# Two block ends without GpSimd's drain in a kernel of convolution, mixture of experts and recurrence

## The edit

Both blocks are opened with `no_gpsimd_drain=True`.

```diff
@@ -1229,7 +1229,7 @@
                     eng.wait_ge(sent[u], (n - u) * (2 * G * 16 // AHEAD))
                     eng.sem_inc(pace, 1)
 
-            with nc.Block() as block:
+            with nc.Block(no_gpsimd_drain=True) as block:
                 @block.sync
                 def _(sp):
                     lin.load(sp)
```

## The program it belongs to

```python
x = x + _L0_conv_ref(_ln_c(x), ...)      # pair products over protein and compound, gated
t = _to_tokens(x)                        # 16384 tokens
t = t + _L0_ffn_ref(_ln_t(t), ...)       # 8 experts, the best 2 of each token
x = x + _L1_conv_ref(_ln_c(x), ...)      # as the first, with masks
t = t + _L1_ffn_ref(_ln_t(t), ...)       # a gated recurrence along 64 steps

# _L0_ffn_ref
probs = jax.nn.softmax(xt @ Wr + br, axis=-1)
top_p, top_idx = jax.lax.top_k(probs, 2)
weights = top_p / top_p.sum(axis=-1, keepdims=True)
h = jax.nn.gelu(jnp.einsum('end,edh->enh', xe, W1) + b1[:, None, :], approximate=False)
y = jnp.einsum('enh,ehd->end', h, W2) + b2[:, None, :]
out = (weights[:, :, None] * sel).sum(axis=1)    # sel: y of the two chosen experts
```

## Baseline

| | |
|---|---|
| median of 3 runs | 2257.28 us (2257.18 to 2268.9) |
| span of the profiled execution | 2257.4 us; the page has no other time for it |
| projection and pair sums of the first step (to the barrier of L130) | 0 to 508.8 us |
| dispatch, block of L1232 | 508.8 to 904.9 us |
| experts, block of L1525 | 904.9 to 1417.6 us |
| recycle, L129 and L130 | 1417.6 to 1418.7 us |
| second convolution, blocks of L473 to L992 | 1418.7 to 1842.9 us |
| recurrence, block of L1964 | 1842.9 to 2224.9 us |
| last sums and stores, block of L2030 | 2224.9 to 2257.4 us |

### Profiler output for the unedited kernel

One profiled execution on the slowest core, in us unless ns is written; L12 is line 12 of the kernel. 1 busy time (PEld: TensorE's weight loads), 2 busy tenths in 40 slices (PEclk: granted clock), 3 DMA queues, 4 the chain that ended last, 5 costly groups with the idle time before them and its releaser, 6 DMA issues. The chain is left out here.

```text
span 2257.4 us, 48343 instructions
## 1 busy us (share of the span) xinstructions
PE 1756.7 (78%) x11055; PEld 1507.4 (67%) x11055; DVE 1461.8 (65%) x6046; ACT 1255.3 (56%) x3198; POOL 1186.0 (53%) x1844
## 2 busy tenths in 40 slices
PE   6967798885755540899999997477866579999995
PEld 5957688883534340899999997355864357878884
DVE  6965898976875640444444443698338977777776
ACT  5765989964543310565665664344446656665554
POOL 5855777740677776355555556688546520002220
PEclk9988999995555555999999999688986779999998
DMA  4021444422222153222222220784862100000004
GB/s 155 0 76 49 123 122 121 119 70 67 84 76 76 53 154 69 82 78 75 76 76 75 74 78 29 221 225 116 142 128 61 51 1 0 0 0 0 0 0 150
DMA packets 247581, 177.99 MB, mean 79 GB/s; under 512 B 93415, under 2 KB 213541, under 8 KB 247468
## 3 DMA queue, kind: packets, MB, share of 16 engines
q1 hardware_dynamic: 230060, 142.71, 23.6%
q0 software_dynamic: 17408, 34.00, 4.5%
HBM read 123.76 MB, written 54.97 MB: 79 GB/s over the span
## 5 line engine op out<-in xcount | busy, mean ns | idle before, releaser
L1597 POOL DMA_INDIRECT choices<-y,small x288 | 286.1, 993 | 225.4 <-ACT y L1627 155.2
L1279 POOL DMA_INDIRECT sorted_tokens<-work x256 | 249.6, 975 | 138.0 <-issue 77.4
L1660 PEld LDWEIGHTS banks<-w,hidden 128*128 128x128 f32 x2304 | 268.1, 192 | 5.5
L1660 PE MATMUL banks<-w,hidden 128*128 128x128 f32 x2304 | 268.5, 275 | 0.0
L1710 PEld LDWEIGHTS banks<-small 128*128 128x128 f32 x1536 | 192.8, 191 | 62.7 <-issue 32.4
L1710 PE MATMUL banks<-small 128*128 128x128 f32 x1536 | 225.2, 283 | 12.1 <-ACT small L1744 8.6
L1791 POOL COPY work_again<-small 128x128 f32 x128 | 38.4, 300 | 349.8 <-DVE small L1774 349.8
L388 PE MATMUL banks<-ident,small 128*128 128x128 f32 x640 | 120.3, 306 | 120.2 <-ACT small L375 74.3
L1701 PE MATMUL banks<-ab_tiles,small 128*128 (+1 forms) x768 | 210.0, 383 | 1.1 <-DVE small L1974 1.1
L1627 ACT ACTIVATE y<-y,small 128x128 f32<-128x128 f32 x288 | 92.3, 391 | 196.3 <-DVE y L1568 196.3
L375 ACT ACTIVATE small<-small 128x128 f32<-128x128 f32 x384 | 161.7, 484 | 34.5 <-POOL small L352 33.9
(11 more groups left out here) (267 smaller groups left out, 4536.6 us busy)
## 6 DMA issues: line engine op xcount, KB each, us to landing
small<-L_conv_protein_pair SPq DMA_DIRECT2D x128, 256.0 KB
rows<-sorted_tokens SPq DMA_DIRECT2D x72, 262.0 KB, 2.9
ab_tiles<-choices SPq DMA_DIRECT2D x32, 512.0 KB, 3.9
work_again<-L_conv_protein_pair SPq DMA_DIRECT2D x32, 512.0 KB, 7.5
x_tiles<-x SPq DMA_DIRECT2D x32, 256.0 KB, 3.7
work<-x SPq DMA_DIRECT2D x32, 256.0 KB, 2.9
after_mixture<-x_tiles SPq DMA_DIRECT2D x32, 256.0 KB, 2.2
work_again<-after_mixture SPq DMA_DIRECT2D x32, 256.0 KB, 2.7
```

The source lines that it names most:

```text
L1279: pool.indirect_dma_start(out=self.sorted, out_offset=bass.IndirectOffsetOnAxis(ap=where[:, u // BATCH, u % BATCH * G + t, k:k + 1], axis= ...
L1597: pool.indirect_dma_start(out=self.out, out_offset=bass.IndirectOffsetOnAxis(ap=where[:, u, t:t + 1], axis=0), in_=y[:, u % 4, t, :], in_o ...
L1660: last = pe.matmul(out[:, t * P:(t + 1) * P], hidden[:, u % 2, h, t * P:(t + 1) * P], w2[:, u % 2, h * P:(h + 1) * P], start=h == 0 and t ...
```

## A guess before measuring

GpSimd's drain was taken as the last thing awaited at both block-end barriers, with no engine busy all the time. 2257.4 − 5.3 − 6.5 = 2245.6, given as 2245.5 us; own range 2244.3 to 2247.5, wide range 2244.3 to 2252.5.

## On the chip

Faster: a run takes 0.6% less time than it did.

The changed kernel takes 2249.0 us, median of 10 runs (2241.9 to 2258.6), against 2263.5 us of the kernel before, also 10 runs (2255.1 to 2271.4): ratio 0.994, 95% interval 0.9915 to 0.9967. A second comparison gave 2248.8 against 2259.1 us, ratio 0.9955 (0.9934 to 0.9977).

A forecast was written before the change was run, and what follows sets the result against it.

The forecast's parts named there:

- The likeliest case: Both block ends, L1232 and L1525: GpSimd's drains go and nothing inherits them, 2245.5 us; chance 0.75.
- First edge, −5.3: End of dispatch block, L1232: removing GpSimd's 5298 ns drain saves 5.3 us, between 5.3 and 5.4.
- Second edge, −6.5: End of experts block, L1525: removing the 6588 ns drain saves 6.5 us, L129's drain inheriting between 0 and 6.588.
- Both rivals that move the cost: Later drains at L129 or L130 take over 6.6 us (chance 0.14) or 5.3 + 6.6 us (chance 0.08).
- The extra semaphore instructions, 0: Other four engines' exits at both edges: separate semaphore instruction costs 0, as they arrive 9 us or more before GpSimd.
- The experts' sends, 0: Experts block: sends starting with the dispatch's unretired get no dearer, cost 0; each could be 0.47 us longer before setting pace.
- The slower rival: Experts block: each send must make its own room and waits; about 2392 us if sends take twice 983 ns; chance 0.03.
- What follows only shifts: All stages after the barriers move forward by the same amount, their chains not tied to a time of day.
- the first rival: After the experts block, L129's or L130's drain takes over the 6.6 us: 2252.0 us; chance 0.14.
- the wrong side of 0.5%: Whole kernel: gain within 0.5% of no change, the line at 2246.0 us; chance 0.43, against 0.54 for faster.
- the price of 21 and 23 ns a send: Both long drains read as GpSimd's bookkeeping on sends: 5298 / 256 = 21 ns and 6588 / 288 = 23 ns each.
- both move: Nothing in the experts retires sends, so the drain in `recycle` pays 5.3 + 6.6 us: 2257.3, no change; chance 0.08.

The follow-up runs named there:

- the first kernel with extra drains: Kernel before plus waits and plain GpSimd drains after 8, 16, 32, 64, 128 further sends in both blocks; dispatch drains 714, 1354, 2651, 5264, 5264 ns, no total time given.

## Looking back

### Why the prediction was right, step by step

The likeliest case held: both drains go, nothing takes them over.

1. *First edge, −5.3.* The edge went from 5.7 to 0.4 us. Right: VectorE's first copy of the experts starts 0.7 us behind the last wait, as forecast, and with the drain put back behind the barrier nothing was lost.
2. *Second edge, −6.5.* Measured −6.6. The low end of the bounds, L129's own price, was the right one: 198 ns after the change. The 0.1 us that I put on it wasn't needed. Both rivals that move the cost fell, with this trace and with the two kernels that do one block each.
3. *The extra semaphore instructions, 0.* The latest of them is ScalarE's at L1525, behind a drain that ends at 1403.3 + 1.3 = 1404.6, still 8.8 us before GpSimd's at 1413.4; the forecast's "9 us or more" counted from where the drains start.
4. *The experts' sends, 0.* Median 983 ns before and after, and the waits for ScalarE 150.2 us against 155.2; the 5.0 us are all in the first of them, which counts from the last dispatch send and so held the drain. The slower rival needed 0.51 us a send; the most that the traces show is 1.9 us at two places, before the change too. Sends do get dearer where the list fills, then, which the medians of the earlier trace rows hid.
5. *What follows only shifts.* 838.7 and 838.3 us, within the spread of the traces.

What was off is the level: 2245.5 forecast, 2249.0 measured, 3.5 us more. The sum started from the span of one execution, 2257.4, where 2260.6, the median of all runs before, would have given 2260.6 − 11.8 = 2248.8. Of these 3.2 us, 1.8 are my "nothing to add around" the span: the time of the profiled execution after is 2254.67, 1.8 us above its span of 2252.9, and the other runs show the same. I had compared a span with the median of only three times, which was low, and took their nearness for an identity. The other 1.4 us are that the profiled execution was itself a little quicker than the median. So 2249.0 lies outside the forecast's own range of 2244.3 to 2247.5, and about midway between the forecast and the 2252.0 of the first rival, which the wide range took in as well: that the time fell into the wide range says little, and it is the traces that tell the two apart. The chance put on the wrong side of 0.5% was fair: the first comparison says 0.59%, the second 0.45%, and the gain lies on that line.

Wrong, without harm to the sum, was the price of 21 and 23 ns a send. It came from dividing a total by all sends that had been issued. The runs show 82 ns for each that is unretired, 64 and 80 of them. With the wrong divisor "both move" looked better than it was. One reading beside it was off too: the 122 ns after the recurrence stand behind no work that still lasts, since GpSimd's last copy there ends at 2215.8 and the drain starts at 2221.5.

The Trainium skill, "PSUM — Partial Sum Buffer", section "Engine vs sequencer instructions", says that a drain waits for the engine to go fully idle. Here that isn't the whole of it: in the kernel after, GpSimd goes on 0.4 us behind its last wait for the experts' sends, clears semaphores and sets memory within 1.6 us, and L130's plain drain takes 48 ns, so no work of 6.6 us was left to wait for. The 5.3 us came back where a plain drain stood right behind the dispatch, before any clearing of semaphores.

The Trainium skill, "DMA: Bandwidth & Descriptors", sections "Terms" and "The descriptor swizzle" (16 B and 9 write descriptors), with "SBUF — State Buffer", section "SBUF size: 192, 224, or 256?" (16 KiB for the rings), gave the estimate of 1024 / 9 = 113 sends. The runs agree with the estimate: 9.3 us of drain after 113, 0.94 after 114 in the experts. What I drew from it, that with a full ring both drains should be alike, was wrong: a full list isn't what the drain meets, since a batch goes each time that it fills, and the rest at the block's end depends on the count.

### What to carry to other kernels

In this kernel a plain drain on GpSimd behind indirect sends of 128 rows costs about 82 ns for each send that it hasn't retired, although all have landed, up to 9.3 us at 113. Sends of another shape weren't tried. Where the block already waits on the sends' semaphores, as here, that drain can be left out of the barrier, or put where GpSimd has nothing to do. Before dividing a cost by a count, vary the count: one kernel with drains after 8, 16, 32 and 64 items told more than both totals did.

### What the runs showed of the hardware

Beside the list of 113 sends and its batches, the spread of the times was not expected. Some 10 of its 17 to 21 us show in the first protein block (between the barriers of L693 and L866), ahead of the change: it took 306.5 us in the profile before and 315.9 after. The change isn't the reason: with both blocks changed and the drain put back behind the barrier it took 308.0, and in the first kernel with extra drains, which has neither block changed, 316.6. Of the nine profiles six have 305.4 to 308.0 us and three 315.9 to 316.6. The rest of the spread wasn't traced. Windows of its tail (from:to, length, busy us of PE, PEld, DVE, ACT, POOL, then granted clock, DMA share, GB/s), before:

```profile
480.00:490.00 10.00, 7.30 (x58) 6.45 (x56) 7.71 (x35) 8.67 (x22) 5.50 (x14) 1.00 0.15 44
490.00:508.00 18.00, 15.74 (x138) 15.34 (x136) 6.71 (x10) 0.77 (x2) 0.00 (x0) 1.00 0.00 1
```

and after:

```profile
480.00:490.00 10.00, 7.72 (x60) 7.03 (x60) 4.92 (x15) 6.32 (x16) 2.51 (x6) 0.98 0.01 2
490.00:508.00 18.00, 18.00 (x86) 18.00 (x86) 3.97 (x6) 0.00 (x0) 0.00 (x0) 0.50 0.00 1
```

The products of L841 in the same tail, from 460 to 520 us, before and then after:

```profile
L841 PE MATMUL banks<-ab_tiles,work x172: 269/288/358, 461.3 to 506.6; 128*128 128x64 f32 x172
```

```profile
L841 PE MATMUL banks<-ab_tiles,work x165: 269/406/407, 459.7 to 513.9; 128*128 128x64 f32 x165
```

In the long execution TensorE works on at a granted clock of 0.50 (1.2 GHz) until the block ends, and the median product takes 406 ns instead of 288. Just before, from 480 to 490 us, PE was busy 7.30 and 7.72 of 10 us at a clock of 1.00 and 0.98, much alike. Why it falls in some executions and not in others no run here tells. Nor is it settled why a plain drain behind L129 pays nothing, why a drain pays 82 ns a send where a batch pays 18, why batches are of 64 in the dispatch and of 101 to 104 in the experts, and where in the dispatch they are paid: no send there starts late as the 114th of the experts does.
